# Two of the first graph's first-layer aggregates as three single-pass products of halves, with another order on VectorE

**Trace summary.** One profiled execution on the slowest core, in us unless ns is written; L12 is line 12 of the kernel. 1 busy time (PEld: TensorE's weight loads), 2 busy tenths in 40 slices (PEclk: granted clock), 3 DMA queues, 4 the chain that ended last, 5 costly groups with the idle time before them and its releaser, 6 DMA issues.

```text
span 83.9 us, 1458 instructions; the slowest of 8 cores (82.5 to 83.9 us)
## 1 busy us (share of the span) xinstructions
PE 73.7 (88%) x472; PEld 65.8 (78%) x472; DVE 56.8 (68%) x180; ACT 40.9 (49%) x83; POOL 33.8 (40%) x63
## 2 busy tenths in 40 slices
PE   3996599979949999999999999999999999999400
PEld 2785598678827889899688998899999999999300
DVE  2060475414896823999933679958999889999960
ACT  2410530070204926305799999999927340225220
POOL 4000009276008959722531340030630195966450
PEclk9999999999999999999999999999999999999997
DMA  1969989995100000000000000000000000000643
GB/s 18 308 90 231 189 330 349 300 335 191 42 0 0 4 0 0 0 0 0 0 0 12 4 0 0 0 0 0 8 0 0 0 0 0 0 12 0 250 149 101
DMA packets 3272, 6.13 MB, mean 73 GB/s; under 512 B 448, under 2 KB 1856, under 8 KB 3264
## 3 DMA queue, kind: packets, MB, share of 16 engines
q1 hardware_dynamic: 2976, 5.77, 22.7%
q10 hardware_dynamic: 288, 0.27, 1.0%
HBM read 4.98 MB, written 1.05 MB: 72 GB/s over the span
## 4 chain that ended last, share of the span: by engine, by line
PE 65%; DVE 14%; DMA 9%; issue 4%; ACT 2%; POOL 2%; POOLq 1%; SPq 0%; DVEq 0%; ACTq 0%
PE bank L231 14%; PE bank L233 14%; PE bank L232 14%; PE bank L297 11%; DMA xt<-in_x_t 9%; PE bank L263 3%; DVE r L627 3%; DVE r L632 3%; PE bank L242 2%; PE bank L247 2%; PE bank L308 2%; DVE stats L638 2%; PE bank L252 2%; POOL dh L890 1%; DVE y L621 1%
## 5 line engine op out<-in xcount | busy, mean ns | idle before, releaser
L901 POOL TENSOR_TENSOR rstd<-var_eps,minus_half 128x1 f32<-128x1 f32 (+1 forms) x12 | 7.3, 608 | 13.2 <-DVE var_eps L646 13.1
L915 POOL TENSOR_TENSOR u<-u,bias 128x256 f32<-128x256 f32 x8 | 6.4, 805 | 14.3 <-ACT u L457 14.2
L297 PE MATMUL bank<-u,at 128*128 128x256 f32 x48 | 12.0, 379 | 0.0
L297 PEld LDWEIGHTS bank<-u,at 128*128 128x128 f32 x48 | 8.8, 190 | 1.0
L233 PE MATMUL bank<-r_hi,m_lo 128*128 128x256 f32 x32 | 9.1, 283 | 0.0
L232 PE MATMUL bank<-r_lo,m_hi 128*128 128x256 f32 x32 | 9.1, 283 | 0.0
L231 PE MATMUL bank<-r_hi,m_hi 128*128 128x256 f32 x32 | 9.0, 283 | 0.0
L231 PE MATMUL bank<-v_hi,m_hi 128*128 128x258 f32 x32 | 9.0, 283 | 0.0
L233 PE MATMUL bank<-v_hi,m_lo 128*128 128x258 f32 x32 | 9.0, 281 | 0.0
L896 POOL TENSOR_TENSOR r<-at,ident 128x128 f32<-128x128 f32 x8 | 4.3, 563 | 11.6 <-DMA at<-in_adj_t 11.6
L232 PE MATMUL bank<-v_lo,m_hi 128*128 128x256 f32 x32 | 9.0, 280 | 0.0
(11 more groups left out here) (92 smaller groups left out, 200.3 us busy)
## 6 DMA issues: line engine op xcount, KB each, us to landing
at<-in_adj_t SPq DMA_DIRECT2D x4, 512.0 KB, 11.4
xt<-in_x_t SPq DMA_DIRECT2D x2, 256.0 KB, 5.2
xt<-in_x_t SPq DMA_DIRECT2D x1, 512.0 KB, 8.5
e_leaky<-in_w SPq DMA_DIRECT2D x2, 256.0 KB, 11.1
out<-y SPq DMA_DIRECT2D x1, 512.0 KB, 2.9
out<-y SPq DMA_DIRECT2D x4, 128.0 KB, 2.2
bk_rep<-in_bk SPq DMA_DIRECT2D x1, 384.0 KB, 12.3
kern_raw<-in_kern ACTq DMA_DIRECT2D x1, 256.0 KB, 3.5
```

Source lines behind the costliest of these rows:

```text
L297: last = pe.matmul(agg_ps(g, i), left, xkd[g][:, j, :], start=(j == 0), stop=(j == NB - 1))
L901: pool.tensor_tensor(rstd[layer][g][:, i:i + n], var_eps[layer][g][:, i:i + n], minus_half[:, 0:n], ALU.pow).then_inc(rstd_done[layer][g], n)
L915: pool.tensor_tensor(u10[g][:, i, 1, :], u10[g][:, i, 1, :], bias1[:, :], ALU.add)\
```

**Timings so far.**

| what | value |
|---|---|
| time, median of 3 runs | 85.91 us (85.08 to 86.09) |
| profiled execution: its time, span of its slowest core | 85.71 us, 83.9 us |
| spans of the eight cores | 82.5 to 83.9 us |
| TensorE clock granted, by core | 0.980 to 0.995 |
| busy: TensorE | 73.7 us (88%) |
| busy: VectorE | 56.8 us (68%) |
| busy: ScalarE, GpSimd | 40.9 us (49%), 33.8 us (40%) |
| chain that ended last, by engine | TensorE 65%, VectorE 14%, DMA 9%, issue 4% |
| TensorE's longest waits in the span | 1.7 us for ScalarE's `kern_hi`, 1.4 us at the start, 1.2 us for VectorE's sum `y` (L621), 0.5 us for ScalarE's `u` (L444) |

**Task.**

```python
Ah = A + eye                                  # 512 x 512, one per graph
dh = rsqrt(sum(Ah, axis=-1))
An = dh[:, :, None] * Ah * dh[:, None, :]
out = relu(einsum('bnm,bmf,fc->bnc', An, X, kernel) + bias)
x = layernorm(x + out)
# second layer: Xw = x @ Wv + bv; e = leaky_relu(sj + si + ab)
# alpha = A * exp(e); T = alpha / (sum(alpha) + 1e-12)
# H = x @ Wk[0] + T @ (x @ Wk[1]) + T @ T @ (x @ Wk[2]) + biases
x = layernorm(x + relu(H))
```

**Change tried.** For the first graph, the third and fourth aggregate are made of halves: `aggregate_halves(2)` and `aggregate_halves(3)` take the place of `aggregate(0, 2)` and `aggregate(0, 3)`. ScalarE makes the high parts of four adjacency blocks, of two diagonal blocks and of `xkd`; VectorE makes the low parts of the adjacency blocks and of `xkd`, GpSimd that of the diagonal blocks. VectorE's list takes these in, and the second graph's sums (`sum_pair(1, 1)`, `sum_pairs(1)`) move ahead of the residual of the first graph's second block. GpSimd raises the first graph's row sums in groups of one and three in place of two and two. The halves lie in buffers that the second layer fills later.

```diff
+            def aggregate_halves(i):
+                if i == 2:
+                    pe.wait_ge(ah_lo_done, NB)
+                    pe.wait_ge(diag_lo_done, 1)
+                    pe.wait_ge(xkd_lo_done, 2)
+                for j in range(NB):
+                    left = ((diag_hi[:, i, :], diag_lo[:, i, :]) if j == i
+                            else (ah_hi[:, j, rows(i)], ah_lo[:, j, rows(i)]))
+                    last = three_passes(agg_ps(0, i), [(*left, xkd_hi[:, j, :], xkd_lo[:, j, :])],
+                                        start=(j == 0), stop=(j == NB - 1))
+                last.then_inc(agg_done[0], 1)
...
             unturn_x(0, 2)
-            aggregate(0, 2)
+            aggregate_halves(2)
             degrees(1, 0, 1)
             unturn_x(0, 3)
-            aggregate(0, 3)
+            aggregate_halves(3)
...
+            def high_adj(j):
+                act.wait_ge(ld_at[0][j // 2], 16)
+                act.activation(ah_hi[:, j, :], at[0][:, j, :], ACT.Copy).then_inc(ah_hi_done, 1)
+
+            def high_diag():
+                act.wait_ge(loop_added[0], NB)
+                act.activation(diag_hi[:, 2:4, :], diag[0][:, 2:4, :], ACT.Copy).then_inc(diag_hi_done, 1)
+
+            def high_xkd(b):
+                act.wait_ge(xkd_done[0], b + 2)
+                act.activation(xkd_hi[:, b:b + 2, :], xkd[0][:, b:b + 2, :], ACT.Copy).then_inc(xkd_hi_done, 1)
...
             high_xt(1, 1)
+            for j in range(NB):
+                high_adj(j)
+            high_diag()
             for i in range(NB):
                 scale_xk(0, i)
+            high_xkd(0)
+            high_xkd(2)
             high_w2s()
...
+            def low_adj(j):
+                dve.wait_ge(ah_hi_done, j + 1)
+                dve.tensor_tensor(ah_lo[:, j, :], at[0][:, j, :], ah_hi[:, j, :].bitcast(F32), ALU.subtract)\
+                   .then_inc(ah_lo_done, 1)
+
+            def low_xkd(b):
+                dve.wait_ge(xkd_hi_done, b // 2 + 1)
+                dve.tensor_tensor(xkd_lo[:, b:b + 2, :], xkd[0][:, b:b + 2, :], xkd_hi[:, b:b + 2, :].bitcast(F32),
+                                  ALU.subtract).then_inc(xkd_lo_done, 1)
...
             sum_pair(0, 0)
+            low_adj(0)
+            low_adj(1)
             sum_pair(0, 1)
+            low_adj(2)
             pick_degrees(0)
+            low_adj(3)
             take_score_weights()
+            sum_pair(1, 0)
+            low_xkd(0)
             make_h0(0, 0)
             make_r0(0, 0)
-            sum_pair(1, 0)
+            low_xkd(2)
+            sum_pair(1, 1)
+            sum_pairs(1)
             make_h0(0, 1)
             make_r0(0, 1)
             row_stats(0, 0, 0)
             row_stats(0, 0, 1)
-            sum_pair(1, 1)
-            sum_pairs(1)
             moments(0, 0, 0)
...
+            def low_diag():
+                pool.wait_ge(diag_hi_done, 1)
+                pool.tensor_tensor(diag_lo[:, 2:4, :], diag[0][:, 2:4, :], diag_hi[:, 2:4, :].bitcast(F32),
+                                   ALU.subtract).then_inc(diag_lo_done, 1)
...
-            root_degrees(0, 0)
-            root_degrees(0, 2)
+            root_degrees(0, 0, 1)
+            root_degrees(0, 1, 3)
+            low_diag()
             for j in range(NB):
                 add_loop(1, j)
```

More of the change, by code:

```diff
@@ L87, in graph_layers @@
         m_hi, m_lo = per_graph(sb, "m_hi", [P, NB, N], F32R), per_graph(sb, "m_lo", [P, NB, N], F32R)
-        s_hi, s_lo = m_hi, m_lo
+        ah_hi, ah_lo, s_hi, s_lo = m_hi[0], m_lo[0], m_hi, m_lo
         deg_terms = sb("deg_terms", [P, NB, P])
@@ L94, in graph_layers @@
         r_hi, r_lo = per_graph(sb, "r_hi", [P, NB, F], F32R), per_graph(sb, "r_lo", [P, NB, F], F32R)
-        v1_hi, v1_lo = r_hi, r_lo
+        xkd_hi, xkd_lo, v1_hi, v1_lo = r_hi[0], r_lo[0], r_hi, r_lo
         r0 = per_graph(sb, "r0", [P, NB, F])
@@ L108, in graph_layers @@
         diag = [blocks(r1[g], 0) for g in range(GRAPHS)]
+        diag_hi, diag_lo = blocks(v2_lo[0], 0), blocks(v2_lo[0], 2)
         deg1, dh = per_graph(sb, "deg1", [P, NB]), per_graph(sb, "dh", [P, NB])
@@ L149, in graph_layers @@
         loop_added = per_graph(sem, "loop_added")
+        ah_hi_done, ah_lo_done = sem("ah_hi_done"), sem("ah_lo_done")
+        diag_hi_done, diag_lo_done = sem("diag_hi_done"), sem("diag_lo_done")
+        xkd_hi_done, xkd_lo_done = sem("xkd_hi_done"), sem("xkd_lo_done")
         blocks_summed = per_graph(sem, "blocks_summed")
@@ L886, in _, with root_degrees @@
         def _(pool):
-            def root_degrees(g, i):
+            def root_degrees(g, i, n):
                 pool.wait_ge(const_done, 5)
-                pool.wait_ge(deg1_done[g], i + 2)
-                pool.tensor_tensor(dh[g][:, i:i + 2], deg1[g][:, i:i + 2], minus_half[:, 0:2], ALU.pow)\
-                    .then_inc(dh_done[g], 2)
+                pool.wait_ge(deg1_done[g], i + n)
+                pool.tensor_tensor(dh[g][:, i:i + n], deg1[g][:, i:i + n], minus_half[:, 0:n], ALU.pow)\
+                    .then_inc(dh_done[g], n)
             def add_loop(g, j):
@@ L959, in _ @@
             make_shift(0, 0, 0, 2)
-            root_degrees(1, 0)
-            root_degrees(1, 2)
+            root_degrees(1, 0, 2)
+            root_degrees(1, 2, 2)
             low_w2s()
```

**Outcome.** The edit cost 2.3% of the run time.

The changed kernel takes 87.64 us (median of 4 executions, 87.40 to 88.49), the kernel before 85.98 us: ratio 1.023, 95% interval 1.018 to 1.028. The profiled execution took 87.57 us; its eight cores span 83.7 to 85.8 us.

What follows compares the result with a forecast made beforehand. TensorE, busy from about 28 us, gains only by reaching the second graph's first aggregate earlier; its possible 1.7 us becomes a wait for ScalarE's rows, about 0.4 us later. Sum -0.1 to +0.4 us: 86.0 us, range 85.0 to 87.0.

Steps and rivals of the forecast that it cites:

- TensorE's saving: Third and fourth aggregates: eight products as halves save about 0.6 us; with the sum's wait gone, TensorE could gain 1.7 us.
- The gains on TensorE: Before the second graph's first aggregate: three passes take 0.36 us against 0.43 per plain product; together up to 1.7 us.
- the wait of 1.16 us for the second graph's sum: TensorE's wait for VectorE's sum of the second graph's blocks: expected gone, with that sum near 23.5 us.
- TensorE would then wait for ScalarE's scaled rows: At the second graph's first aggregate: TensorE, early by over a microsecond, waits; first scaled block near 28.3 us.
- most of the low parts would fall into VectorE's idle time: VectorE's six added subtractions, 3.9 us: most fall into idle time, such as 2.21 us before the first residual.
- The price of 0.65: VectorE's 128x512 subtractions for the low parts: two take 1.29 us, so six take 3.9 us.
- The second residual: On VectorE, behind the second low part of xkd and the two sums: estimated at 23.5 us.
- The second graph's scaled rows: ScalarE's scaling, from 27.44 us before: chain moves by about 0.4 us, to 27.85.
- the sum of -0.1 to +0.4 us: Whole kernel: net change forecast, as TensorE's saving turns into a wait before the second graph's first aggregate.
- The way named for the other side: VectorE waits at xkd's first low part for ScalarE, slipping 1.5 us or more: about 87.7 us; slower by over 2%, 0.11.

Runs made afterwards that it cites:

- the two edits together: Changed kernel with low adjacency parts behind the first graph's second sum and roots in groups of two and two: 85.84 to 86.48 us, ratio 1.006 to the kernel before.

**Why the prediction was wrong: TensorE's saving was swallowed as forecast, but preparing the halves delays the row sums and the scaled rows.**

The main cause of the loss is the preparation of the halves, not the products. The way to the second graph's first aggregate runs through VectorE, GpSimd and ScalarE; on core 0 that aggregate starts at 29.53 us where it did at 28.14, and behind it nothing changed (55.85 and 55.94 us to the end, medians of eight cores). Ahead of it, the time from VectorE's first sum to its first pick of row sums grew from 3.62 to 4.57 us, since low parts now stand between, and the time from the pick to the aggregate grew from 12.22 to 12.52. That is 1.25 of the 1.66 us. With the low parts moved behind the second sum and the roots again in groups of two and two, the ratio to the kernel before fell from 1.023 to 1.006.

- **The gains on TensorE were foreseen rightly.** Passes of halves follow each other every 0.12 us, and the wait of 1.16 us for the second graph's sum went away. It was also right that TensorE would then wait for ScalarE's scaled rows: it does, for 0.54 us, after 0.44 us for a residual. With the preparation kept and the products plain, the way from the second residual to the second graph's first aggregate took 4.93 to 4.98 us on the eight cores, with halves 4.94 to 4.95: the faster products bought nothing.
- **The step that failed first: that most of the low parts would fall into VectorE's idle time, at 0.65 us each, with nothing charged for the row sums behind them.** Two of the low parts stand ahead of the second sum that the first graph's row sums wait for; VectorE had been idle there for 0.58 us on core 0, and the pair took 1.76. The price of 0.65 came from a place where GpSimd was idle, but here GpSimd adds the identity: the pair took 1.76 us in place of 1.29, and the sum 0.94 in place of 0.69. With GpSimd's additions narrowed from 128 to 2 columns the pair was back at 1.29 and the sum at 0.68, and the time from the first sum to the first pick fell from 4.57 to 3.91 us. With the low parts moved behind the sum it was 3.77, and the kernel took 86.5 and 86.9 us. A VectorE operation with two inputs that began while GpSimd was adding took longer: on the changed kernel's cores 0, 4 and 6 the first sum began 0.12 us ahead of GpSimd and took 0.69 us, on the five others it began after it and took 0.95. The Trainium skill, SBUF — State Buffer, section SBUF: two separate sides, says that a VectorE operation with two SBUF inputs and a GpSimd operation that reads SBUF want the same pair of ports, which the one that starts first holds for its whole instruction while the other is blocked. The trace agrees as to which one is slowed, by those 0.69 and 0.95 us. It does not agree that the other is blocked throughout: from 12.44 to 16.04 us core 0 finished four additions and four VectorE operations, 3.60 us, where 0.64 us for an addition, as before the change, and 0.69 for a VectorE operation would add up to 5.3.
- **The step that was left out: GpSimd's new grouping of roots.** The forecast has no term for it. The root of one column took 0.56 us and that of three 1.16, where two of two columns took 1.38 together; the second of them held ScalarE for 0.78 us, and VectorE waited 1.61 us for the high part of `xkd`. With groups of two and two back, that wait was 1.11 us and the time from the pick to the aggregate 12.10 us in place of 12.52: 0.42 us. It does not add to the other loss in full: with the low parts already behind the sum, the same regrouping gave 0.06 us (12.66 to 12.60), as VectorE's own work took the place of the wait.
- **Counted from the first pick, the forecast came out, in part by luck.** The second residual was forecast at 23.5 us, 1.74 later than its 21.76 before; counted from the pick it came 1.73 later (7.57 us behind it in place of 5.84). The second graph's scaled rows were forecast 0.41 us later and came 0.40 later. On the clock of the execution both missed by 1.08 us (24.58 for 23.5, 28.93 for 27.85), and that is what the pick itself came later, 17.01 us for 15.92: the sum of -0.1 to +0.4 us held nothing for it, and on core 0 the aggregate came 1.39 us later. It is luck that the later part fits so closely, as the roots' 0.42 us were not in it.
- **The way named for the other side hit the time, but not the cause.** It had VectorE wait at the first low part of `xkd` for ScalarE, and a time near 87.7 us. VectorE did wait 1.61 us there and the time was 87.64, but the wait ended 4.11 us behind the pick (21.12 and 17.01 us), and before, VectorE's wait for its first residual had ended 4.11 us behind it too (20.03 and 15.92); the larger loss arose ahead of the pick.
- **The order is a gain, and the halves cost more than it gives.** The new order of sums without any halves took 0.991 of the time before (0.988 to 0.994) and 11.23 us from the first pick to the aggregate. The same order with halves, low parts behind the second sum and roots two and two, needs 12.60. So low parts and what goes with them cost 1.4 us there, more than the 1.0 us that the order gives.
- **Open.** The two stretches account for 1.25 us of 1.66. In the profiled execution the first sum also started 0.38 us later by the median, which no other variant shows, and one core waited 2.60 us for the second graph's adjacency; how much of the rest each of these makes was not measured apart. Likewise the two edits together gain some 1.5 us by the ratios, but 0.82 us in these stretches; where the rest comes from is not shown.

**What to carry to other kernels.**

Price a new operation at the place where it will run, with the neighbour engine's work beside it: VectorE's two-input operations took a third longer when they began while GpSimd was adding. Before an engine that shows little waiting is made faster, follow the chain to the engines that feed its next operand: here a quicker product only lengthened a wait, while the order of VectorE's list alone, with no work added, gained 0.9%.

**What the hardware showed that was not expected.**

A root on GpSimd doesn't go by a fixed price. The groups of it on the changed kernel's core 0 (line, engine, operation, shapes, count, busy us, mean ns of one):

```profile
L940 POOL TENSOR_TENSOR dh<-deg,minus_half 128x2 f32<-128x2 f32 x2 | 1.4, 703 | 0.0
...
L940 POOL TENSOR_TENSOR dh<-deg,minus_half 128x3 f32<-128x3 f32 x1 | 1.2, 1152 | 0.1
...
L940 POOL TENSOR_TENSOR dh<-deg,minus_half 128x1 f32<-128x1 f32 x1 | 0.6, 556 | 1.4 <-DVE deg L645 1.4
```

One column took 556 ns, two 703, three 1152: the third cost 449 ns, the second 147. The three columns took 1152 to 1157 ns on every core of each profile that has them.

The slowing goes both ways: GpSimd's four additions took 3.48 us on the changed kernel's core 0, 0.87 each, with VectorE's operations one behind the other beside them, and 2.58 us before, with two sums beside them. An addition took as long at 2 columns as at 128, as the groups show of the kernel in which the first graph's additions were narrowed to 2 columns (core 6):

```profile
L948 POOL TENSOR_TENSOR r<-at,ident 128x2 f32<-128x2 f32 x4 | 2.5, 643 | 9.0 <-DMA at<-in_adj_t 9.0
L948 POOL TENSOR_TENSOR r<-at,ident 128x128 f32<-128x128 f32 x4 | 2.5, 637 | 0.1
```

So the narrow ones freed VectorE beside them, although each kept GpSimd busy for 0.64 us.

On two cores of the changed kernel the granted TensorE clock fell during the first graph's aggregates. Stretches of core 1 (from:to us, then length, TensorE's busy time and count, granted clock, DMA share, GB/s):

```profile
14.00:16.00 2.00, 1.56 (x7) 1.00 1.05 248
...
18.00:20.00 2.00, 1.51 (x7) 0.89 0.97 311
20.00:22.00 2.00, 2.00 (x7) 0.50 0.28 111
```

In 20 to 22 us it is at 0.50, the lower of its two levels, 1.2 GHz, after a stretch from 14 to 16 us in which TensorE was busy for 1.56 of 2 us; core 0 was busy for only 1.15 of 2 us there and kept the full clock, so these rows don't tell what made it fall. Of the first graph's aggregates, the eight MATMUL records that start at 18.72 us on core 1 took 2.99 us, the same eight on core 0 1.99. Cores 1 and 4 needed 12.84 and 12.90 us from the pick to the second graph's first aggregate, five others 12.51 to 12.52: most of the lost clock fell into the wait that was there anyway.
